# One fused attention and expert layer on eight cores: the instruction streams of four engines and the PSUM banks in another order

## What was changed

The four strings are replaced; no function changes. Every task is still done, with the same instructions, bytes and loads. What differs is the order on each engine, the bank of nearly every task, and, for tasks that more than one engine can do, which engine does it. Of the 32 weight copies VectorE had 10, ScalarE 5 and GpSimd 17; they become 13, 6 and 13. VectorE evacuates `rows:1,3` where it had evacuated `rows:0,2`; ScalarE evacuates `turned:1,2`, which VectorE had; `x2T:1` goes from ScalarE to VectorE and `x2l:1` from VectorE to GpSimd. Both lists still start the TensorE work with the same opening tasks and end it with `down:1,4 down:1,5 combine:4 combine:5`. The diff, cut to the beginnings and the ends of the four lists:

```diff
 PE_ORDER = """
-dev:1@6 center@0 K:0@6 K:1@0 dev:2@1 K:2@6 rows:0,0@2 rows:0,1@3 rows:0,2@1 dev:3@4 rows:0,3@3 K:3@5 rows:1,0@2 rows:1,1@0 rows:1,2@1 rows:1,3@3
-max:0@2 max:1@0 max:2@6 V:1@1 dev:4@2 rows:2,0@0 V:2@3 max:3@6 max:4@4 rows:2,1@0 max:5@1 rows:2,2@6 rows:2,3@2 max:6@0 max:7@4 max:8@1 max:9@6 V:3@5
-K:4@0 max:10@3 max:11@4 V:4@1 max:12@6 max:13@2 max:14@3 scores:0@4 max:15@5 scores:1@6 scores:2@1 scores:3@4 max:16@6 scores:4@2 rows:3,0@1
...
-over:1@0 wT:1@3 sdown turned:1,0@6 hT:1,1@3 overw:1@4 part:5@5 gather:1,2@0 hT:1,2@1 turned:1,1@3 hT:1,3@6 down:1,0@2 down:1,1@4 gu:1,4@0 gu:1,5@6
-down:1,2@1 down:1,3@0 combine:0 combine:1 turned:1,2@6 combine:2 hT:1,4@0 hT:1,5@1 combine:3 down:1,4@6 down:1,5@0 combine:4 combine:5
+dev:1@0 center@1 K:0@1 K:1@0 dev:2@2 K:2@1 rows:0,0@3 rows:0,1@2 dev:3@0 rows:0,2@2 rows:0,3@3 K:3@4 rows:1,0@5 rows:1,1@0 rows:1,2@6 max:0@5 max:1@1
+rows:1,3@2 V:1@3 max:2@1 dev:4@5 rows:2,0@0 V:2@3 max:3@0 max:4@1 max:5@4 rows:2,1@6 max:6@0 max:7@2 V:3@1 max:8@4 rows:2,2@6 max:9@5 V:4@0 max:10@2
+max:11@6 rows:2,3@4 max:12@5 K:4@3 max:13@6 max:14@5 scores:0@4 scores:1@0 scores:2@2 scores:3@1 max:15@6 max:16@4 max:17@5 scores:4@0 scores:5@6
...
+gu:1,3@5 over:1@2 hT:1,0@0 wT:1@1 hT:1,1@6 part:5@3 sdown turned:1,0@1 hT:1,2@5 turned:1,1@4 hT:1,3@2 gather:1,2@6 overw:1@1 down:1,1@4 down:1,0@1
+gu:1,4@6 gu:1,5@4 down:1,2@5 down:1,3@1 combine:0 hT:1,4@4 hT:1,5@3 combine:1 turned:1,2@5 combine:2 combine:3 down:1,4@5 down:1,5@1 combine:4
+combine:5
...
 ACT_ORDER = """
-dev:1 center hi:0 dev:2 hi:1 rows:0,0 dev:3 rows:0,3 rows:1,0 rows:1,1 rows:1,2 hi:2 rows:1,3 V:1 rows:2,0 dev:4 rows:2,1 rows:2,2 V:2 hi:3 rows:2,3
...
-copy:1,1 gather:1,1 tanh:1,0 Y:0,5 rpT:1 tanh:1,1 copy:1,2 hT:1,0 tanh:1,2 tanh:1,3 hT:1,1 turned:1,0 copy:1,3 copy:1,12 gather:1,2 copy:1,13
-turned:1,1 hT:1,2 tanh:1,4 tanh:1,5 Y:1,0 hT:1,5 Y:1,4 Y:1,5
+dev:1 center hi:0 dev:2 rows:0,0 hi:1 dev:3 rows:1,0 rows:0,2 rows:0,3 hi:2 rows:1,1 V:1 rows:2,0 rows:1,2 V:2 rows:2,1 dev:4 hi:3 rows:2,2 V:3
...
+Y:0,4 route:1 stanh:1 hT:0,5 gather:1,0 gather:1,1 rpT:1 tanh:1,0 copy:1,4 tanh:1,1 Y:0,5 copy:1,10 tanh:1,2 hT:1,1 tanh:1,3 wT:1 turned:1,0
+turned:1,1 gather:1,2 copy:1,15 hT:1,3 Y:1,0 hT:1,2 tanh:1,4 tanh:1,5 Y:1,2 hT:1,5 turned:1,2 Y:1,4 Y:1,5
...
 DVE_ORDER = """
-stats:0 var:1 rope:0 sum:0 rope:1 sum:1 var:2 rows:0,1 rows:0,2 lo:1 rope:2 var:3 sum:2 max:0 max:1 lo:2 max:2 rope:3 max:3 max:4 max:5 whole:0,0
-whole:0,1 whole:0,2 var:4 mt:0 max:6 max:7 max:8 max:9 max:10 max:11 max:12 whole:1,0 whole:1,1 whole:1,2 mt:1 max:13 max:14 max:15 max:16 rope:4
...
+stats:0 var:1 rope:0 sum:0 rope:1 sum:1 var:2 rows:0,1 lo:1 rope:2 var:3 sum:2 max:0 max:1 rows:1,3 lo:2 max:2 rope:3 max:3 max:4 max:5 whole:0,0
+whole:0,1 whole:0,2 mt:0 max:6 max:7 var:4 max:8 max:9 max:10 max:11 max:12 whole:1,0 whole:1,1 whole:1,2 mt:1 max:13 max:14 max:15 max:16 rope:4
...
 POOL_ORDER = """
-pad rstd:0 scale:0 rstd:1 scale:1 lo:0 rstd:2 scale:2 queries:0 rstd:3 scale:3 queries:1 sum:3 rstd:4 scale:4 queries:2 lo:3 causal:0 causal:1
...
-copy:1,15 sw:1,2
+pad rstd:0 scale:0 rstd:1 scale:1 lo:0 rstd:2 scale:2 queries:0 rstd:3 scale:3 queries:1 queries:2 sum:3 rstd:4 lo:3 causal:0 causal:1 scale:4
...
+causal:93 causal:94 causal:95 rstd2:1 x2l:1 copy:1,2 copy:1,3 sw:1,0 sw:1,1 copy:1,5 copy:1,6 copy:1,7 copy:1,8 copy:1,12 copy:1,13 sw:1,2
...
```

More of the change, by code:

```diff
@@ L127 @@
 PE_ORDER = """
-dev:1@6 center@0 K:0@6 K:1@0 dev:2@1 K:2@6 rows:0,0@2 rows:0,1@3 rows:0,2@1 dev:3@4 rows:0,3@3 K:3@5 rows:1,0@2 rows:1,1@0 rows:1,2@1 rows:1,3@3
-max:0@2 max:1@0 max:2@6 V:1@1 dev:4@2 rows:2,0@0 V:2@3 max:3@6 max:4@4 rows:2,1@0 max:5@1 rows:2,2@6 rows:2,3@2 max:6@0 max:7@4 max:8@1 max:9@6 V:3@5
-K:4@0 max:10@3 max:11@4 V:4@1 max:12@6 max:13@2 max:14@3 scores:0@4 max:15@5 scores:1@6 scores:2@1 scores:3@4 max:16@6 scores:4@2 rows:3,0@1
-scores:5@3 scores:6@4 scores:7@5 max:17@2 av:0 max:18@6 max:19@1 max:20@3 max:21@4 scores:8@5 max:22@2 scores:9@6 scores:10@0 scores:11@5 scores:12@1
@@ L132 @@
[L132 to L147, removed]
@@ new lines @@
+max:11@6 rows:2,3@4 max:12@5 K:4@3 max:13@6 max:14@5 scores:0@4 scores:1@0 scores:2@2 scores:3@1 max:15@6 max:16@4 max:17@5 scores:4@0 scores:5@6
+scores:6@2 scores:7@1 rows:3,0@4 av:0 max:18@4 max:19@1 scores:8@3 max:20@5 max:21@2 scores:9@4 scores:10@6 scores:11@0 scores:12@3 av:1 scores:13@4
+scores:14@5 scores:15@6 max:22@1 max:23@0 out:0@2 rows:3,1@3 rows:3,2@5 max:24@1 max:25@4 max:26@0 av:2 rows:3,3@5 max:27@4 max:28@1 max:29@3
+rows:4,0@0 scores:16@6 max:30@5 max:31@4 scores:17@2 max:32@1 scores:18@0 scores:19@6 rows:4,1@3 scores:20@2 scores:21@0 max:33@5 max:34@6 scores:22@4
@@ new lines @@
+av:3 max:35@1 scores:23@5 scores:24@4 max:36@0 scores:25@6 out:1@5 max:37@2 scores:26@1 rows:4,2@4 max:38@0 scores:27@6 max:39@1 scores:28@2 av:4 av:5
+scores:29@2 scores:30@6 max:40@3 max:41@0 max:42@5 max:43@2 max:44@1 max:45@4 out:2@6 scores:31@3 av:6 av:7 rows:4,3@5 max:46@2 scores:32@1
+scores:33@3 scores:34@4 out:3@5 max:47@6 max:48@0 scores:35@2 scores:36@1 aT:0@5 max:49@3 scores:37@6 max:50@4 scores:38@0 max:51@2 max:52@1
+scores:39@5 y:0@3 scores:40@4 scores:41@6 scores:42@0 max:53@2 max:54@5 max:55@3 av:8 av:9 scores:43@1 scores:44@2 max:56@0 x2T:0@6 scores:45@5
@@ new lines @@
+max:57@4 max:58@1 scores:46@3 max:59@2 lg:0@6 scores:47@5 max:60@0 sgate:0@3 scores:48@1 max:61@6 scores:49@5 scores:50@4 max:62@2 av:10 max:63@3
+scores:51@4 scores:52@6 max:64@2 scores:53@5 scores:54@1 scores:55@4 max:65@3 rank:0@6 count:0@0 av:11 scores:56@1 scores:57@4 gather:0,0@6
+scores:58@3 max:66@2 scores:59@1 max:67@5 gather:0,1@4 scores:60@6 max:68@0 max:69@3 gu:0,0@1 scores:61@0 scores:62@4 max:70@5 max:71@6 max:72@3
+scores:63@0 before:0@4 av:12 scores:64@6 scores:65@4 scores:66@0 max:73@5 sup:0@2 max:74@4 scores:67@5 hT:0,0@1 scores:68@0 scores:69@3 max:75@2
@@ new lines @@
+max:76@6 max:77@5 max:78@1 scores:70@4 scores:71@0 scores:72@2 scores:73@6 max:79@3 scores:74@4 number:0@5 av:13 down:0,0@1 gu:0,1@0 gu:0,2@2 gu:0,3@1
+scores:75@0 hT:0,1@4 scores:76@6 scores:77@5 rpT:0@3 av:14 av:15 scores:78@5 scores:79@6 scores:80@2 wT:0@4 scores:81@0 out:4@5 scores:82@3
+scores:83@6 out:5@1 scores:84@2 scores:85@5 scores:86@0 over:0@1 overw:0@4 av:16 scores:87@5 hT:0,2@1 scores:88@0 scores:89@4 gather:0,2@2 scores:90@1
+scores:91@5 scores:92@0 scores:93@6 scores:94@3 turned:0,0@4 out:6@1 scores:95@2 gu:0,4@5 av:17 av:18 av:19 av:20 down:0,2@1 out:7@5 turned:0,1@2
@@ new lines @@
+hT:0,3@4 hT:0,4@3 aT:1@5 part:6@6 y:1@5 part:0@2 down:0,1@0 gu:0,5@3 down:0,4@4 down:0,3@0 x2T:1@6 part:1@5 turned:0,2@1 lg:1@2 sgate:1@6 part:2@1
+part:3@2 rank:1@5 count:1@0 sup:1@4 rpT:1@0 part:4@1 before:1@5 hT:0,5@2 gather:1,0@6 gather:1,1@5 number:1@2 down:0,5@1 gu:1,0@2 gu:1,2@4 gu:1,1@0
+gu:1,3@5 over:1@2 hT:1,0@0 wT:1@1 hT:1,1@6 part:5@3 sdown turned:1,0@1 hT:1,2@5 turned:1,1@4 hT:1,3@2 gather:1,2@6 overw:1@1 down:1,1@4 down:1,0@1
+gu:1,4@6 gu:1,5@4 down:1,2@5 down:1,3@1 combine:0 hT:1,4@4 hT:1,5@3 combine:1 turned:1,2@5 combine:2 combine:3 down:1,4@5 down:1,5@1 combine:4
@@ L150 @@
+combine:5
 """
 ACT_ORDER = """
-dev:1 center hi:0 dev:2 hi:1 rows:0,0 dev:3 rows:0,3 rows:1,0 rows:1,1 rows:1,2 hi:2 rows:1,3 V:1 rows:2,0 dev:4 rows:2,1 rows:2,2 V:2 hi:3 rows:2,3
-V:3 V:4 exp:0 exp:1 exp:2 exp:3 exp:4 exp:5 exp:6 rows:3,0 exp:7 exp:8 exp:9 exp:10 exp:11 sums:0 exp:12 exp:13 exp:14 rows:3,1 hi:4 rows:3,2 exp:15
-rows:3,3 rows:4,0 exp:16 exp:17 exp:18 exp:19 exp:20 sums:1 exp:21 exp:22 exp:23 rows:4,1 exp:24 exp:25 rows:4,2 exp:26 sums:2 exp:27 exp:28 rows:4,3
-exp:29 exp:30 exp:31 sums:3 exp:32 exp:33 exp:34 exp:35 exp:36 aT:0 exp:37 exp:38 exp:39 exp:40 exp:41 exp:42 exp:43 exp:44 x2T:0 exp:45 exp:46 exp:47
@@ L156 @@
[L156 to L159, removed]
@@ L160 @@
-copy:1,1 gather:1,1 tanh:1,0 Y:0,5 rpT:1 tanh:1,1 copy:1,2 hT:1,0 tanh:1,2 tanh:1,3 hT:1,1 turned:1,0 copy:1,3 copy:1,12 gather:1,2 copy:1,13
-turned:1,1 hT:1,2 tanh:1,4 tanh:1,5 Y:1,0 hT:1,5 Y:1,4 Y:1,5
+dev:1 center hi:0 dev:2 rows:0,0 hi:1 dev:3 rows:1,0 rows:0,2 rows:0,3 hi:2 rows:1,1 V:1 rows:2,0 rows:1,2 V:2 rows:2,1 dev:4 hi:3 rows:2,2 V:3
+rows:2,3 V:4 exp:0 exp:1 exp:2 exp:3 exp:4 exp:5 exp:6 rows:3,0 exp:7 exp:8 exp:9 exp:10 exp:11 sums:0 exp:12 exp:13 exp:14 hi:4 rows:3,1 rows:3,2
+rows:3,3 exp:15 rows:4,0 exp:16 exp:17 exp:18 exp:19 exp:20 exp:21 exp:22 sums:1 exp:23 exp:24 exp:25 exp:26 rows:4,1 exp:27 exp:28 sums:2 exp:29
@@ new lines @@
+rows:4,2 exp:30 exp:31 sums:3 rows:4,3 exp:32 exp:33 exp:34 exp:35 exp:36 aT:0 exp:37 exp:38 exp:39 exp:40 exp:41 exp:42 x2h:0 exp:43 exp:44 exp:45
+x2T:0 exp:46 exp:47 stanh:0 exp:48 exp:49 exp:50 sums:4 exp:51 exp:52 exp:53 exp:54 exp:55 exp:56 exp:57 gather:0,0 exp:58 exp:59 exp:60 gather:0,1
+tanh:0,0 exp:61 exp:62 route:0 exp:63 exp:64 exp:65 exp:66 exp:67 hT:0,0 exp:68 exp:69 exp:70 exp:71 sums:5 exp:72 exp:73 Y:0,0 tanh:0,1 exp:74
```

(40 more changed lines are left out.)

## The program it belongs to

```python
x = L0_attn_x                                   # (1, 2048, 128), float32
x = x + attn(layernorm(x), W_Q, W_K, W_V, W_O)
x = x + ffn(layernorm(x), router_w, router_bias, gate_w, up_w, down_w, sgate_w, sup_w, sdown_w)

# attn: 16 heads of 8
scores = einsum('bhsd,bhtd->bhst', rope(Q), rope(K)) / sqrt(8)
attn = softmax(where(causal, scores, -inf))
out = einsum('bhst,bhtd->bhsd', attn, V) -> (b, s, 128) @ W_O.T

# ffn: flat is (2048, 128)
scores = softmax(flat @ router_w.T + router_bias)
topk_scores, topk_idx = top_k(scores, 4); topk_scores /= topk_scores.sum()
h = silu(einsum('nd,ehd->neh', flat, gate_w)) * einsum('nd,ehd->neh', flat, up_w)
expert_out = einsum('neh,edh->ned', h, down_w)
out = sum over the four chosen of expert_out * topk_scores
out = out + (silu(flat @ sgate_w.T) * (flat @ sup_w.T)) @ sdown_w.T
```

## The kernel as it stood

| engine | busy us | share of the span | instructions |
|---|---|---|---|
| TensorE matmul (PE) | 124.6 | 95% | 1724 |
| TensorE weight load (PEld) | 101.3 | 77% | 1724 |
| VectorE (DVE) | 99.7 | 76% | 314 |
| ScalarE (ACT) | 84.3 | 64% | 232 |
| GpSimd (POOL) | 55.9 | 42% | 127 |

### Profiler output for the unedited kernel

How to read it: one execution, slowest core, us unless ns; L and a number is a source line. 1 busy time by engine, 2 the same in 40 slices (tenths; PEclk the granted TensorE clock), 3 DMA queues, 4 the chain that set the end, 5 groups by cost and what they waited for, 6 DMA issues and landing times.

```text
span 131.5 us, 4699 instructions; the slowest of 8 cores (129.9 to 131.5 us)
## 1 busy us (share of the span) xinstructions
PE 124.6 (95%) x1724; PEld 101.3 (77%) x1724; DVE 99.7 (76%) x314; ACT 84.3 (64%) x232; POOL 55.9 (42%) x127
## 2 busy tenths in 40 slices
PE   5979999969989999999999999999999999999992
PEld 5858999847766987789768787778889797578782
DVE  5239899979989999889999988868444689644550
ACT  3037999974957973965798495489833266729320
POOL 7354785927681735023324102469830100099000
PEclk9999999999999999999999999999999999999999
DMA  3999940006200002500940480000000000000000
GB/s 98 182 276 317 342 177 2 7 6 175 75 4 11 1 10 41 200 12 1 292 194 5 149 336 0 10 1 7 0 5 0 5 2 5 0 5 2 0 25 20
DMA packets 4614, 9.87 MB, mean 75 GB/s; under 512 B 1776, under 2 KB 2800, under 8 KB 4592
## 3 DMA queue, kind: packets, MB, share of 16 engines
q1 hardware_dynamic: 4592, 9.57, 23.7%
HBM read 9.31 MB, written 0.26 MB: 73 GB/s over the span
## 4 chain that ended last, share of the span: by engine, by line
PE 80%; DMA 7%; DVE 3%; ACT 3%; POOL 3%; issue 1%; POOLq 0%
PE ring L757 55%; PE acc L757 13%; DMA maxima<-mturned 4%; PE ring L812 4%; DMA qbd<-maxima 3%; PE ring L767 2%; PE ring L995 2%; PE ring L952 2%; POOL qbd L566 2%; ACT prob L662 1%; ACT square L635 1%; DVE masked L1105 1%; PE ring L864 1%; POOL preq L558 1%; ACT preq L647 0%
## 5 line engine op out<-in xcount | busy, mean ns | idle before, releaser
L662 ACT ACTIVATE prob<-ring 128x512 f32<-128x512 f32 (+3 forms) x96 | 40.2, 481 | 12.6 <-PE ring L757 10.5
L1108 DVE TENSOR_REDUCE pmax<-ring 128x1 f32<-128x512 f32 x48 | 31.6, 679 | 1.9 <-PE ring L757 1.8
L757 PE MATMUL ring<-qbd,kst 128*128 128x512 f32 (+2 forms) x96 | 30.6, 384 | 1.3 <-DMA qbd<-maxima 1.1
L757 PE MATMUL ring<-kst,qbd 128*128 128x512 f32 (+1 forms) x80 | 26.1, 394 | 0.6 <-POOL qbd L566 0.6
L578 POOL TENSOR_SCALAR_AFFINE_SELECT prob<-prob 128x64 f32<-128x64 f32 x64 | 15.8, 260 | 22.8 <-ACT prob L662 21.4
L757 PEld LDWEIGHTS ring<-qbd,kst 128*128 128x128 f32 x96 | 16.7, 188 | 6.5 <-DMA qbd<-maxima 2.0
L757 PEld LDWEIGHTS acc<-prob,vext 128*9 128x9 f32 x768 | 15.6, 91 | 3.6 <-issue 1.7
L1105 DVE CUSTOM_DVE_ANT_0 masked<-ring,two 128x256 f32<-128x256 f32 (+1 forms) x32 | 17.3, 549 | 0.9 <-PE ring L757 0.8
L757 PE MATMUL acc<-prob,vext 128*9 128x128 f32 (+7 forms) x768 | 17.9, 242 | 0.0
L757 PEld LDWEIGHTS ring<-kst,qbd 128*128 128x128 f32 x80 | 13.8, 188 | 3.3 <-POOL qbd L566 1.1
L532 POOL TENSOR_TENSOR rstd<-veps,mhalf 128x4 f32<-128x4 f32 (+2 forms) x7 | 6.3, 903 | 15.8 <-DVE veps L1053 12.6
(11 more groups left out here) (172 smaller groups left out, 220.8 us busy)
## 6 DMA issues: line engine op xcount, KB each, us to landing
ew<-ew_in SPq DMA_DIRECT2D x9, 768.0 KB, 7.1
xT<-xT_in SPq DMA_DIRECT2D x4, 256.0 KB, 5.9
two<-two_in SPq DMA_DIRECT2D x1, 304.0 KB, 7.0
one<-one_in SPq DMA_DIRECT2D x1, 208.5 KB, 3.3
three<-three_in SPq DMA_DIRECT2D x1, 162.0 KB, 7.5
two<-two_in SPq DMA_DIRECT2D x1, 130.0 KB, 4.9
xq<-xq_in SPq DMA_DIRECT2D x1, 128.0 KB, 3.2
xT<-xT_in SPq DMA_DIRECT2D x1, 128.0 KB, 4.3
```

The lines of the kernel that those rows point to most:

```text
L662: act.activation(prob[:, u % NPROB, :, col0(u):], scores[:, :, col0(u):], ACT.Exp, scale=SCALE).then_inc(read_sem("scores", u), 1)
L757: return nc.tensor.matmul(o, a, b, start=start, stop=stop, skip_group_check=True)
L1108: dve.tensor_reduce(found, bank("max", q)[:, 0:w], AX, ALU.max).then_inc(read_sem("max", q), 1)
```

## Measured

| | before | after |
|---|---|---|
| median of 20 runs, us | 133.76 | 134.12 |
| profiled execution, us | 133.18 | 134.03 |
| its eight spans, us | 129.9 to 131.5 | 129.0 to 132.3 |
| TensorE busy, slowest core, us | 124.6 | 124.5 |

What follows compares the result with a forecast made beforehand. The prediction took TensorE to bound the kernel almost everywhere; -0.4 us from visible waits took 133.69 to 133.3 us, with about as little from hidden waits not subtracted; range 131.6 to 134.9 us.

Steps and rivals of the forecast that it cites:

- TensorE bounds the kernel, at an unchanged clock: Almost everywhere, TensorE is busy 124.6 of 131.5 us; both kernels do the same matmuls at the same granted clock.
- Only waits that the old trace shows can change: On TensorE, the change can win only idle time, or waits too short to show; the record shows little to win.
- 0.6 us for the first maxima and 0.6 us for GpSimd: TensorE's waits the order can touch: 0.6 us for first row maxima, two of 0.6 us in all for the query operand.
- The first crossing 0.1 to 0.4 us earlier: First maxima start crossing DRAM 0.1 to 0.4 us earlier; the larger evacuation VectorE takes over ahead can give that back.
- Weight copies and the new evacuation at no cost: VectorE's three more weight copies fall in its slack; ScalarE's new evacuation near the end fits under the combines' matmuls.
- The sum of -0.4 us: Whole kernel: -0.4 us from TensorE's visible waits, taking 133.69 to 133.3 us, with an uncertainty larger than that.
- a second gain of about the same size, from short hidden waits: Short waits hidden under the modelled ends give about as little as the visible waits' -0.4 us.
- The way to the other side that the forecast named: VectorE and ScalarE, nearly full at 14 to 20 us, release banks later; TensorE stalls, 1.5 us more, 135.2 us; slower 0.17.

## Afterwards

### Why the forecast missed: the sum left out the crossings of the later phases

A crossing is the way of one phase's row maxima by a small store to DRAM and a small load into the query operand, which the first score matmul of the phase needs; the room is the time from that load's landing to the moment at which TensorE gets there. Phases count from 0 to 7. The cores 0 and 1, 2 and 3, 4 and 5, 6 and 7 are called pairs.

- **TensorE bounds the kernel, at an unchanged clock: right.** It was busy for 124.6 us before and 124.5 us after, on the slowest cores, at a mean granted clock of 0.997 to 1.000 on all cores (the 2.4 GHz level).
- **Only waits that the old trace shows can change: this step failed.** The forecast read one core's list, with 0.6 us for the first maxima and 0.6 us for GpSimd, and took these for all that the order could touch. A wait that does not show can still be made. On an undisturbed core the old order had 1.6, 1.2 and 2.0 us of room at the first scores of phases 4, 5 and 6; the new one left 1.3, 0.3 and 1.1 us. The forecast priced the crossing from one pair of rows of phase 0 (2.29 + 1.96 us) and never asked how far the crossing varies, though the old kernel's slowest core had a store of 3.14 us in phase 4. On one core of each pair in both profiled executions the load alone took 2.5 to 3.5 us in phases 5 and 6 instead of 1.8 to 2.0.
- **Main cause.** With too little room, those cores stall. On core 7, with spans of 131.5 us before and 132.2 us after, the landing came 0.1 and 0.7 us ahead of TensorE in phases 5 and 6 before, and 0.9 and 0.5 us behind it after; TensorE's listed waits for the maxima rose from 1.1 us, most of it in phase 0, to 2.1 us, in phases 4 to 6. The metric is the slowest of eight. The mean over cores stayed (130.65 and 130.55 us), the fastest core gained 0.8 us (130.05 to 129.24), the slowest lost 0.9 (131.42 to 132.31); the old order's spans are of a later occasion, and the ratio of 1.0054 is a loss of 0.7 us.
- **The runs that settle it.** With six of the nine expert loads cut from 768 to 64 KB, which left the experts to use the weights of the first eight, the load of the maxima took 1.8 to 2.1 us everywhere in phases 4 to 6, and the new order took 131.97 us against 132.74 us for the old order with the same cut: ratio 0.995 (0.992 to 0.998), where it is 1.0054 (1.0032 to 1.0076) with full loads. And with the crossings of these phases made 1.4 us longer by a second store, the new order took 139.04 us and the old one 137.05 us, from four runs of each.
- **A part that is not the expert loads.** On two cores of the new order, 1 and 7, the stall of phase 4 (0.9 and 0.7 us) came from a store of 3.3 and 3.1 us, and in phase 5 the stores took 2.4 to 3.0 us on all cores, 1.8 to 2.3 before, which is about two thirds of the room lost there. Each of the 156 stores over 2.04 us in all eight traces had a packet of program instructions in its time, also those with small expert loads, and no store without one took over 1.51 us. No run changed this fetching alone.
- **Whose loads are they?** During the slow load of phase 6 the core's own DMA engines moved nothing for 2.8 us (1.5 us on a fast core). Over five traces with full expert loads, of both orders, 55 of 320 loads of maxima took over 2.2 us: all in the four phases in which expert loads are issued right behind them, never on both cores of a pair in one phase, and each time on the core that by its own clock issued later. In 18 runs of the new kernel, 46 of the 72 pairs had exactly one core above 131.0 us and none had two; paired in other ways, 6 to 8 of 72 had two. So the cores of such a pair are slow by turns, as when the one that is behind meets the other's expert loads. No run cut the loads of one core of a pair alone, so that it is the partner's load, and at what point of its way the small one waits, is inferred, not shown.
- **The first crossing 0.1 to 0.4 us earlier: wrong, and of no weight.** The transposed maxima of phase 0 were ready at 22.9 to 23.9 us, and at 22.2 to 23.0 before. TensorE came later too (about 28 us, 26.4 before), so it waited less, 0.3 us at most beside 0.6 to 1.0, and the new order made the delay good before phase 7 on undisturbed cores.
- **Weight copies and the new evacuation at no cost: not contradicted.** From the first scores of phase 7 to the end the cores took 43.2 to 43.4 us, and 43.6 to 44.0 before. No run put the copies back alone.
- **The sum of -0.4 us: right in kind for an undisturbed core, wrong for the metric.** The fastest core gained 0.8 us, and with small expert loads the mean of the spans fell by 1.0 us. The sum named a second gain of about the same size, from short hidden waits, and did not take it off. What it did not have is the stall of the later crossings, up to 2.1 us on one core. The measured 134.12 us lies inside the stated range of 131.6 to 134.9 us, but by luck: a gain twice as large as forecast and a loss that was not in the sum nearly cancel, and the sign came out the other way.
- **The way to the other side that the forecast named**, banks released late around 14 to 20 us: TensorE does stand there, 5.48 us busy of 6.00 where it was 6.00, and waits 0.5 us for VectorE's low part of the keys. But all cores do so, by 0.3 to 0.5 us, also those that end earlier than any core of the old order, and with small expert loads the new order is the faster one in spite of it. It is not the cause.
- **An attempt to give the room back** by putting two or three other tasks ahead of the first scores of phases 4, 5 and 6 removed the two levels (spans of 132.6 to 133.6 us) and took 135.49 us: 1.25, 1.4 and 1.0 us were lost at the three places on every core, as ScalarE idled for up to 2.48 us ahead of its exponentials and TensorE then waited 1.7 us for banks. In this attempt later scores did not pay for the room that they gave; whether earlier maxima would, no run tried.
